# Six instead of four projection fills of the next head ahead of the output stage

### Which function is being tuned?

```python
qkvz = (x @ W_qkvz).reshape(B, T, HK, 2 * DK + 2 * VR * DV)
q, k, v_pre, z_pre = split(qkvz)
y = silu(conv(concat(q, k, v_pre)))            # 4 taps along the tokens, each channel by itself
M = where(tri_s, (k * beta) @ k.T * decay, 0)  # per head and chunk
Tinv = solve_triangular(eye + M, eye)
u, w = Tinv @ (v * beta), Tinv @ (k * beta * exp(g))
# scan over the chunks: v_new = u - w @ S;  o = (q * exp(g)) @ S + attn_loc @ v_new;  S is updated
og = o * silu(z)
og = og * rsqrt(mean(og * og) + EPS) * norm_w
return og.reshape(B, T, -1) @ W_out
```

### What was edited?

TensorE's list and ScalarE's list are changed alike: of the eight fills of the next head, six instead of four stand ahead of `end(prev, ...)`, the output stage of the head before, and two instead of four behind it.

```diff
@@ tensor, body
                 if more:
-                    for f in range(4):
+                    for f in range(6):
                         fill(nxt, f)
                 if prev:
                     end(prev, s, TAIL)
                 if more:
-                    for f in range(4, 8):
+                    for f in range(6, 8):
                         fill(nxt, f)
                 fill_z(s, more)
```

### What did one profiled run look like?

One profiled execution on the slowest core, in us unless ns is written; L12 is line 12 of the kernel. 1 busy time (PEld: TensorE's weight loads), 2 busy tenths in 40 slices (PEclk: granted clock), 3 DMA queues, 4 the chain that ended last, 5 costly groups with the idle time before them and its releaser, 6 DMA issues. The chain is left out here.

```text
span 2626.9 us, 41404 instructions
## 1 busy us (share of the span) xinstructions
PE 2313.2 (88%) x14516; PEld 1950.5 (74%) x14516; DVE 1559.7 (59%) x2819; ACT 1342.3 (51%) x3209; POOL 639.9 (24%) x393
## 2 busy tenths in 40 slices
PE   4899999999989989998999987599979998899978
PEld 2688778778768768878878876488856665799976
DVE  6654764775674684584585543655456665555544
ACT  4356556556555556455555544233335554566642
POOL 1231331332341332243243221100023432100000
PEclk8889989999898999899899998799989998899988
DMA  3101101101201201111110000111001000000010
GB/s 106 41 21 53 41 23 52 41 25 50 57 9 50 57 16 45 55 30 33 53 40 22 13 13 11 44 49 51 20 25 27 24 24 29 1 0 0 0 35 16
DMA packets 144870, 85.45 MB, mean 33 GB/s; under 512 B 85492, under 2 KB 123382, under 8 KB 144696
## 3 DMA queue, kind: packets, MB, share of 16 engines
q1 hardware_dynamic: 144696, 83.23, 11.4%
HBM read 77.82 MB, written 5.37 MB: 32 GB/s over the span
## 5 line engine op out<-in xcount | busy, mean ns | idle before, releaser
L750 ACT ACTIVATE d_padded<-d_f 64x256 f32<-64x256 f32 x512 | 194.3, 379 | 263.8 <-PE d_f L587 252.8
L783 ACT ACTIVATE d_KX<-d_y 128x512 f32<-128x512 f32 x256 | 152.9, 597 | 163.8 <-PE d_y L649 163.8
L2177 ACT ACTIVATE y_e<-y_s,y_nmax 128x256 f32<-128x256 f32 x256 | 119.3, 471 | 102.0 <-DVE y_nmax L2251 102.0
L1116 POOL TENSOR_TENSOR d_fb<-d_fb,k_minus_half 128x8 f32<-128x8 f32 x32 | 53.7, 1679 | 481.5 <-DVE d_fb L975 481.5
L892 DVE TENSOR_SCALAR d_ss<-d_f 128x16 f32<-128x16 f32 x16 | 2.8, 175 | 265.5 <-PE d_f L595 265.5
L2251 DVE TENSOR_REDUCE y_nmax<-y_s 128x2 f32<-128x512 f32 x128 | 88.6, 692 | 109.3 <-PE y_s L1181 109.3
L633 PE MATMUL d_w<-d_w_out,d_L4T 128*128 128x256 f32 x512 | 140.4, 442 | 0.0
L2097 PEld LDWEIGHTS y_o<-y_v,y_pT 128*128 128x128 f32 x1024 | 125.9, 193 | 14.1 <-issue 13.1
L611 PE MATMUL d_f<-a_w_z,k_xnT 128*128 128x256 f32 x512 | 120.1, 389 | 17.4 <-ACT d_z L763 12.8
L633 PEld LDWEIGHTS d_w<-d_w_out,d_L4T 128*128 128x128 f32 x512 | 117.0, 232 | 20.3
L611 PEld LDWEIGHTS d_f<-a_w_z,k_xnT 128*128 128x128 f32 x512 | 96.0, 192 | 47.8 <-ACT d_z L763 18.4
(11 more groups left out here) (425 smaller groups left out, 6531.8 us busy)
## 6 DMA issues: line engine op xcount, KB each, us to landing
d_g_row<-g_rows SPq DMA_DIRECT2D x32, 512.0 KB, 4.6
a_w_k<-W_qkvz SPq DMA_DIRECT2D x16, 512.0 KB, 5.0
a_w_q<-W_qkvz SPq DMA_DIRECT2D x16, 512.0 KB, 5.9
a_w_v<-W_qkvz SPq DMA_DIRECT2D x16, 512.0 KB, 7.1
a_w_z<-W_qkvz SPq DMA_DIRECT2D x16, 256.0 KB, 3.0
d_w_out<-W_out SPq DMA_DIRECT2D x16, 256.0 KB, 2.8
f_w<-W1T SPq DMA_DIRECT2D x22, 128.0 KB, 2.2
f_w<-W3T SPq DMA_DIRECT2D x22, 128.0 KB, 2.4
```

Source lines behind the costliest of these rows:

```text
L750: last = act.activation(padded[j % NCB][64 * half:64 * (half + 1), 2 * (f % 2) + i, TAPS - 1:], front.bank(s, f)[64 * i:64 * (i + 1), half ...
L783: act.activation(out[:, :], ybank[a][:, :], ACT.Copy).then_inc(y_read[a], 1)
L2177: last = act.activation(e[p][:, m, :], scored.bank(s, b)[:, c * T:(c + 1) * T], ACT.Exp, bias=nmax[p][:, 2 * b + c:2 * b + c + 1], accum_o ...
```

### What were the times without the change?

| | |
|---|---|
| time, median of 3 runs | 2618.82 us (2614.47 to 2624.51) |
| span of the profiled execution | 2626.9 us |
| TensorE matmul busy | 2313.2 us, 88% |
| VectorE, ScalarE, GpSimd busy | 1559.7, 1342.3, 639.9 us |
| mean granted TensorE clock | 0.927 |
| fills and their copies, first and last start | L587 from 35.9, L750 to 1459.2 us |

### What was expected?

TensorE was taken to set the pace where the change acts; of 5.8 us per head about 4.2 us fit before the inverted blocks limit, in 14 heads 59 us, giving 2560 us, range 2542 to 2585 us.

### What happened to the run time?

Run time went down by 2.3%.

The kernel now takes 2558.52 us (median of 4 runs, 2557.23 to 2563.09) against 2619.56 us before (4 runs, 2614.47 to 2624.51): ratio 0.9772, 95% interval 0.9752 to 0.9791, 61 us less. The span of the profiled execution is 2556.2 us against 2626.9 us. That difference of 70.7 us is larger than the one of the medians, because the execution profiled before lies above all four of its timed runs.

The account below looks back on a forecast made before the run.

Parts of the forecast that it names:

- The moved fills: Output stage: two fills (some 3.6 us with waits) move into TensorE's gap, so it reaches the inverse products about 4 us earlier.
- The clock: Output products: if the granted clock stays up, nearly 2 us more per head, since about 3.6 us ran at half.
- The limit: Before the inverse products: TensorE also needs eight transfers of inverted blocks, independent of the fills, so 5.8 us doesn't fit whole.
- the 5.8 us: TensorE's possible gain per head up to the inverse products: about 4 us from fills, nearly 2 us from the clock.
- the room that this leaves in each head: Before the inverse products, after the blocks' issue and 2.1 us landing: 4.7 and 3.7 us, so about 4.2 us gained.
- The total: Whole kernel: about 4.2 us in each of 14 heads, 59 us, giving 2560 us.
- The way to slower: Gap before inverse products, clock low through half their 18 us block: some 9 us against 4.2, near 2680; slower 0.03.

### Why was the prediction right, and one term off?

**The main cause** is the gap in TensorE's list and what it did to the clock. Before, TensorE stood still for 3.28 and 0.80 us in the output stage, waiting for GpSimd's scaled output, and then ran the first part of the output products at the lower of its two clock levels (0.50 granted), so that they took 8.90 us. With two fills moved into the gap one wait of 1.12 us is left and the products take 7.14 us at the full clock. The stretch from the store of the masked matrix M to TensorE's first products with its inverted blocks (the inverse products) fell from 34.29 to 29.41 us (mean of the 14 heads that have a neighbour on both sides), 68 us in the profiles; the rest of the head stayed (61.95 and 61.55 us), and the median time fell by 61 us.

**The moved fills.** It was said that two fills would vanish from behind the output products, while the products start no later. In one head read row by row they begin 10.01 us after the store of M, where it was 10.22 us, and 3.60 us of fills follow, not 7.22 us: right. It was also said that GpSimd would still set the start of two of the four output transposes; TensorE now waits only for the last.

**The clock.** Nearly 2 us more were expected if the clock stays up. It stayed up in all 14 heads, where the products took 7.10 to 7.14 us; in the head read row by row they became 1.76 us shorter. That idle time brought the fall is shown by a kernel with the old order in which only spare matmuls, whose result nobody reads, fill the wait: its products took 7.07 us in all 14 heads, and its median was 2593.16 us instead of 2622.32 us, of which the shorter stretches account for 16 us. What the fall costs is shown by a kernel with five fills ahead of the output stage: the clock fell in 4 of its 14 heads, and the stretch took 1.66 us longer there than in the other ten. The Trainium skill, in "TensorE: Matmul & The Clock Gate", section "HAM oscillation — how this bites in real kernels", describes bursts of matmuls that each begin at half clock because of the wait ahead of them, there a wait for a DMA. The traces agree, with 0.50 granted behind the wait for GpSimd and 1.00 where it is filled.

**The limit.** It was said that not all of the 5.8 us fits, since the inverted blocks come back by a chain that doesn't depend on the fills. This holds: their transfers are issued 23.85 us after the store of M in a head before (776.38 less 752.53) and 23.86 us after it in the head that answers to it (748.63 less 724.77), and TensorE now waits for the blocks in 13 of the 14 heads, 5.6 us in all, where in these heads it never did before. With VectorE's elimination cut to 7 of 15 steps the wait goes and the stretch becomes 28.83 us, so the list alone would have given 5.46 us and the limit takes 0.58 us of it.

**The step that was mis-sized** is the room that this leaves in each head: 4.7 and 3.7 us were read in two heads, 4.2 us taken as the mean, and 4.88 us was measured. Two errors made it too small. The 2.1 us to landing were counted from the end of the last issue, though they run from its start; after the change the inverse products start 1.72 us behind that end (754.10 less 748.63 and 3.75), which is less than the shortest landing, 2.0 us. And the issue of 4.81 us in one of the heads was taken as if it stayed; with the change all 14 heads issue in 3.75 to 3.77 us.

**The total** came out closer than its terms: 59 us were predicted and 61 measured, while the profiles show 68 us in the stretch that the change touches. The two aren't of the same executions: the one profiled before has a span of 2626.9 us, more than any of its four timed runs took. The change's head loop also reached its first store 4.5 us later in its profile, and the stretches behind the inverse products, summed over the 14 heads, differ by up to 18 us between the kernels profiled. So a few microseconds of the agreement are luck.

**The way to slower**, a gap in front of the inverse products that keeps the clock down through their block, did not come about: the wait there is 0.8 us at most, and the granted clock in the 18 us block behind it is 1.00 in all 14 heads. By its own terms (9 less 4.2 us, 14 times) it would have given about 2686 us, not 2680 us.

### What carries over to other kernels?

Where TensorE waits in the middle of its list for another engine, look at the granted clock behind the wait too: here the work after the gap lost another 1.7 us in each head. Independent work pulled into the gap paid twice here, up to the next thing that the engine needs; count the room up to it from the start of the last transfer's issue, not from its end. Fill most of it: with six fills ahead one wait of at most 1.2 us was left in each head and the clock stayed up in all 14 heads, with five it stayed up in 10 of them. Seven were not tried; as TensorE already waits for the blocks in 13 of the 14 heads, little can be left to gain there.

### What did the hardware show that was not expected?

Reordering TensorE's list alone gave the whole gain in the heads: with the fifth and sixth fill copied late by ScalarE, the stretch from the store of M to the inverse products was 29.40 us against 29.41 us. TensorE then waited longer for the inverted blocks, 10.2 against 5.6 us in the 14 heads.

A gap filled halfway made the clock uncertain. With five fills ahead, six heads show the same two waits to 0.01 us, 1.39 and 1.25 us with four transposes between them. In four of the six the clock stayed up and the output products took 7.07 us; in the other two it fell, and they took 8.59 and 8.76 us. The profile doesn't show what decides it.

The stretch from the inverse products to the next head's store, which no run here touched, took from 58.1 to 66.6 us in the heads of these profiles, with a granted clock of 1.00 in the shortest and 0.90 in the longest. In the profile with the spare matmuls it was 18 us shorter over the 14 heads than before, with the change 6 us. Why it is long in one head and short in the next was not tried.
